# A scan and a quantized feed-forward on one core: Down handed out later, adds ahead of xl, x2 turned by chunks, products on zeros

## The chip, the cores and the metric

One core of one Trainium2 chip. The time is the device time of one execution of the whole kernel, in microseconds (us). Engines are named PE (TensorE, matrix products and transposes), DVE (VectorE), ACT (ScalarE), POOL (GpSimd) and SP (SyncE, which issues most DMAs).

## What is computed

The input x is 4 sequences of 512 tokens with 512 channels. First a selective scan (16 states a channel), then a norm, then a feed-forward with integer weights (inner size 1792), then a norm:

```python
xp = einsum('bld,rd->blr', x, x_proj_w)          # 16 for dt, 16 B, 16 C
dt = softplus(einsum('blr,dr->bld', xp[..., :16], dt_proj_w) + dt_proj_b)
dA, dBx = exp(dt[..., None] * A), dt[..., None] * B[:, :, None, :] * x[..., None]
h = dA_t * h + dBx_t                             # for every token t
y = einsum('bdn,bn->bd', h, C_t)                 # summed over the 16 states
x2 = layernorm(x + y + D * x)
hid = silu(x2 @ (gate_wq * gate_scale).T) * (x2 @ (up_wq * up_scale).T)
out = layernorm(x2 + hid @ (down_wq * down_scale).T)
```

## The kernel before

The 2048 tokens are cut into 8 units of 256 tokens (two chunks of 128). The program is a list of rounds written out for each engine, `rounds()`, and each round has 16 slots, one for each state n. Round r runs the 16 scans of unit r, and beside them the feed-forward of unit r-1; a piece of its Down projection and its last norm fall in round r+1. Round 8 has no scans, and round 9 holds the last norm of the last unit. A number of tables say in which slot an engine does what. Semaphores join the engines; each engine works strictly in its written order.

In slot s of round r:
- ACT writes exp(dt*A) of the next state into one of two banks `psE` (`exps`, four activations, L484). POOL multiplies dBx for the state after that (`dBx_of`, L669). DVE runs the scan over 128 channels x 1024 (`scan`, L772).
- PE transposes h of the slot before to token order (`h_to_tok`, eight records, L360), each chunk into its own bank `psH0`, `psH1`, which the add of the slot before must have emptied. DVE multiplies by C and adds (`add`, L786, two a slot). In slot 0 the adds of the last state of the unit come first, then the statistics of the first norm (L791 to L800), POOL's power (`rstd_1`, L685) and ACT's `norm1` (L522), which gives x2 in `acc`.
- In slot 1 PE transposes x2 to channel order (`x2_to_chan`, L405). The values, times 2048, are split in two fp16 parts: ACT writes the high part `xh` (`high_x`, L528), DVE the rest `xl` (`low_x`, L805). PE multiplies gate and up weights by both (`tile`, L372): eight products of 256 columns for a tile, three tiles a slot from slot 2 to 10 (`TILES_AT`).
- The products of the hidden values go to `stage` and, again in two parts, to `hp`. Down (`down`, L424) takes 56 products of 512 columns, which `DOWN_AT` hands out to slots 12 to 15 and to 16, which is slot 0 of the next round. DVE scales the result of each chunk (`scaled`, L826), POOL adds x2 (`plus_x2`, L698), and in slots 6 to 9 the second norm follows.
- For the unit two rounds ahead PE projects x in slot 0 (`project_x`, L380; only 48 of the 128 output columns are used) and makes dt in slot 2 (`dt_raw`, L396, which has 17 rows). ACT copies the results out (`take_xp`, `take_c`, `take_z`) and runs `softplus` in slot 13. Rounds 6 and 7 have no unit to project for. In round 0 projections stand in slots 1, 3, 10, 12, and the softplus of unit 2 in slot 0 of round 1.
- In round 0 ACT also converts the integer weights to fp16 (`convert`, L570), one block in each of slots 0 to 12.

Everything on PE that is not h or `psE` shares two banks `psF`; `psum_uses` writes down the order of uses, and a use waits until the use before the last has been read (`fill`, `emptied`). The order of DVE's work in slot 1 is the part that the change turns around:

```python
                    if ffn and s == 1:
                        low_x(r - 1, 0)
                        low_x(r - 1, 1)
                    if 1 <= j < NS * NU and s != 0:
                        add(j - 1, 0)
                        add(j - 1, 1)
```

Of the kernel before, what the change touches and what calls it, by code (L numbers as in the profile page):

```python
# [4 lines left out]
P = 128  # L5
# [35 lines left out]
DOWN_AT = {12: (0, 8), 13: (8, 20), 14: (20, 33), 15: (33, 46), 16: (46, 56)}  # L41
# [7 lines left out]
SOFTPLUS_AT[1, 0] = 2  # L49
SOFTPLUS_AT.update({(q - 2, 13): q for q in range(3, NU)})  # L50

# [3 lines left out]
NORM2_AT = {8: 0, 9: 1}  # L55

# [16 lines left out]
def psum_uses():  # L73

    order = []
    for r in range(NU + 1):
        ffn = r >= 1
        for s in range(NS):
# [4 lines left out]
            if (r, s) in DT_AT:  # L83
                order += [("dt", DT_AT[r, s], 0), ("dt", DT_AT[r, s], 1)]
            if ffn:
                order += [(kind, r - 1, t // 2) for kind, t in tiles_at(r, s) if t % 2 == 0]
# [10 lines left out]
def build(nc, x_d, xc_d, A_log, Dw, xproj, dtw, dt_b, wg, gs, wu, us, wd, dscale, identity, out):  # L97
    ctx = ExitStack()
    with ctx:
# [178 lines left out]
        def _(sp):  # L278
# [46 lines left out]
            for r, scans, ffn, ends, setup in rounds():  # L325
                for s in range(NS if r <= NU else 13):
                    if scans and s % 2 == 0 and r * 8 + s // 2 + 4 < 8 * NU:
                        b_pair(r * 8 + s // 2 + 4)
                    if r == 0:
                        load_weights(s + NST)  # L330
# [14 lines left out]
        def _(pe):  # L345
            def fill(*use):
                n = USE_NO[use]
                if n >= 2:
# [105 lines left out]
            for r, scans, ffn, ends, setup in rounds():  # L454
                for s in range(NS if r <= NU else 2):
                    j = NS * r + s - 1
                    if 0 <= j < NS * NU:
                        h_to_tok(j, 0)
                        h_to_tok(j, 1)
                    if (r, s - 1) in XP_AT:  # L460
                        c_to_tok(XP_AT[r, s - 1], F[bank("xp", XP_AT[r, s - 1], 0)])
                    if ends and s + NS in DOWN_AT:
                        down(r - 2, *DOWN_AT[s + NS])
                    if ffn and s == 1:
                        x2_to_chan(r - 1, 0)
# [3 lines left out]
                    if (r, s) in DT_AT:  # L469
                        dt_raw(DT_AT[r, s], 0)  # L470
                        dt_raw(DT_AT[r, s], 1)
                    if ffn:
# [6 lines left out]
        def _(act):  # L479
# [39 lines left out]
            def norm1(q):  # L519
                for c in range(UC):  # L520
                    act.wait_ge(ln1_nmr, q + 1)
# [436 lines left out]
```

## Time and profile before

| what | value |
|---|---|
| runs | median 627.57 us of 3 (627.52 to 630.41) |
| the profiled execution | 635.48 us, of which the span in the profile is 633.7 us |
| mean granted clock of PE | 0.893 of 2.4 GHz |
| busy share of the span | DVE 85%, PE 82%, POOL 76%, ACT 72% |

The profiled execution is one execution, 1.3% above the median of the runs. In the rows below, times are us from the start of the span. A timeline row gives start, length, engine, line, operation, output and inputs, how many instructions were merged, and in brackets how long the engine had been idle before and what ended that.

### The profile page before, as it was taken

The page shows a single profiled execution, that of the slowest core. Times are in us where ns is not written, and L with a number is a line of the kernel's source. Part 1 is how long each engine was busy: PE and PEld are TensorE (multiplying, and loading weights), DVE is VectorE, ACT ScalarE, POOL GpSimd, SP SyncE. Part 2 cuts the span into 40 slices and gives each one's busy share as a digit, 9 for nine tenths or more (in the row PEclk, how much of TensorE's full clock was granted, in tenths as well). Part 3 has the DMA queues.
Part 4 walks back from the last instruction along what each step waited for, and adds up shares of the span by engine and source line. Part 5 has one row for each costly group of instructions (what it writes and reads, how often), then busy time and mean ns, then how long its engine had stood idle before and what let it go on. Part 6 is the DMA issues. An engine that isn't in the chain of part 4 may idle for free.

```text
span 633.7 us, 10530 instructions
## 1 busy us (share of the span) xinstructions
PE 521.6 (82%) x3495; PEld 388.8 (61%) x3495; DVE 536.6 (85%) x616; ACT 453.6 (72%) x896; POOL 484.8 (76%) x430
## 2 busy tenths in 40 slices
PE   6747579979797879879798779889697869877895
PEld 4434458754596448755596447765586448744772
DVE  3879977899799997999889997999999989997132
ACT  4798765985589955995489955996489646981341
POOL 2787758697969979797969979797989977892052
PEclk9655667999699997999699997999699989999899
DMA  7968012001221012011211012020111110000000
GB/s 222 391 228 304 35 42 77 24 28 34 68 68 51 33 35 96 23 67 34 69 68 50 34 36 68 18 67 34 34 35 51 33 34 35 30 5 1 1 35 34
DMA packets 22920, 41.69 MB, mean 66 GB/s; under 512 B 3265, under 2 KB 7617, under 8 KB 22866
## 3 DMA queue, kind: packets, MB, share of 16 engines
q1 hardware_dynamic: 21776, 40.85, 19.3%
q8 instruction: 28, 0.46, 0.3%
q10 hardware_dynamic: 1090, 0.17, 0.1%
q14 instruction: 26, 0.21, 0.1%
HBM read 36.68 MB, written 4.33 MB: 65 GB/s over the span
## 4 chain that ended last, share of the span: by engine, by line
PE 40%; ACT 35%; issue 11%; DVE 9%; POOL 3%; DMA 2%; SPq 0%; DVEq 0%; POOLq 0%; ACTq 0%
PE psF L372 16%; ACT psE L484 15%; PE psH L360 10%; PE psF L424 7%; ACT sg L538 4%; ACT L484 3%; ACT sg L545 3%; DVE h L772 3%; PE psF L396 3%; ACT L545 3%; ACT hp L560 3%; DVE acc L786 2%; POOL hp L708 2%; PE psF L405 1%; DVE stage L820 1%
## 5 line engine op out<-in xcount | busy, mean ns | idle before, releaser
L669 POOL TENSOR_TENSOR dBx<-u_chan,Bb 128x1024 f32<-128x1024 f32 x126 | 297.5, 2362 | 12.1 <-DVE h L772 8.1
L772 DVE TENSOR_TENSOR_SCAN h<-psE,dBx 128x1024 f32<-128x1024 f32 x128 | 292.3, 2284 | 16.5 <-issue 7.9
L484 ACT ACTIVATE psE<-dt_chan,A 128x255 f32<-128x255 f32 x512 | 211.7, 466 | 18.1 <-DVE h L772 17.8
L360 PE MATMUL psH<-ident,h 128*128 128x128 f32 x1024 | 157.1, 298 | 65.3 <-DVE acc L786 49.1
L786 DVE SCALAR_TENSOR_TENSOR acc<-psH,C_tok,acc 128x512 f32<-128x512 f32 x240 | 167.2, 739 | 25.9 <-PE psH L360 25.7
L360 PEld LDWEIGHTS psH<-ident,h 128*128 128x128 f32 x1024 | 127.2, 153 | 93.5 <-DVE h L772 60.9
L372 PE MATMUL psF<-xh,wu 128*128 128x256 f16 x448 | 115.1, 296 | 24.0 <-DVE stage L820 14.1
L372 PE MATMUL psF<-xl,wu 128*128 128x256 f16 x448 | 114.4, 295 | 0.0
L424 PE MATMUL psF<-wd,hp 128*128 128x512 f16 x448 | 103.6, 379 | 2.5 <-POOL hp L708 2.0
L372 PE MATMUL psF<-xh,wg 128*128 128x256 f16 x448 | 102.0, 275 | 3.7 <-ACT sg L538 2.1
L372 PE MATMUL psF<-xl,wg 128*128 128x256 f16 x448 | 101.9, 275 | 0.0
L708 POOL TENSOR_TENSOR hp<-stage,hp 128x512 f16<-128x512 f32 x56 | 64.3, 1161 | 20.6 <-ACT hp L560 20.4
L424 PEld LDWEIGHTS psF<-wd,hp 128*128 128x128 f16 x448 | 42.7, 98 | 50.3 <-POOL hp L708 4.9
L372 PEld LDWEIGHTS psF<-xh,wu 128*128 128x128 f16 x448 | 47.4, 106 | 41.0 <-DVE stage L820 16.1
L538 ACT ACTIVATE sg<-psF,gs_sb 128x256 f32<-128x256 f32 x112 | 46.3, 466 | 21.4 <-PE psF L372 21.3
L372 PEld LDWEIGHTS psF<-xl,wu 128*128 128x128 f16 x448 | 47.4, 106 | 8.3
L372 PEld LDWEIGHTS psF<-xh,wg 128*128 128x128 f16 x448 | 44.2, 99 | 11.1 <-ACT sg L538 4.0
L372 PEld LDWEIGHTS psF<-xl,wg 128*128 128x128 f16 x448 | 44.2, 99 | 5.3
L820 DVE SCALAR_TENSOR_TENSOR stage<-psF,us_sb,sg 128x256 f32<-128x256 f32 x70 | 30.5, 479 | 19.6 <-PE psF L372 19.6
L560 ACT CAST hp<-stage 128x512 f16<-128x512 f32 x56 | 33.8, 615 | 6.5 <-DVE stage L820 6.2
L554 ACT ACTIVATE stage<-psF,us_sb 128x256 f32<-128x256 f32 x42 | 17.6, 472 | 26.5 <-PE psF L372 26.5
L685 POOL TENSOR_TENSOR rstd<-ve,neg_half 128x2 f32<-128x2 f32 x8 | 5.7, 713 | 40.2 <-DVE nm L800 40.2
(96 smaller groups left out, 471.2 us busy)
## 6 DMA issues: line engine op xcount, KB each, us to landing
Bb<-B_rows SPq DMA_DIRECT2D x63, 256.0 KB, 3.2
x_chan<-in_x_chan SPq DMA_DIRECT2D x8, 512.0 KB, 4.3
x_tok<-in_x SPq DMA_DIRECT2D x8, 512.0 KB, 5.1
out_y<-yb SPq DMA_DIRECT2D x16, 256.0 KB, 2.0
stage<-in_wg SPq DMA_DIRECT2D x2, 896.0 KB, 8.9
stage<-in_wu SPq DMA_DIRECT2D x2, 896.0 KB, 8.5
hp<-in_wg SPq DMA_DIRECT2D x2, 896.0 KB, 8.0
hp<-in_wu SPq DMA_DIRECT2D x2, 896.0 KB, 8.4
```

The lines of the kernel that those rows point to most:

```text
L360: last = nc.tensor.transpose(H[c][:, k * P:(k + 1) * P], h[:, j % 4, k, c * P:(c + 1) * P], ident[:])
L372: last = nc.tensor.matmul(ps[:, i * TU:(i + 1) * TU], w16[:, k, t * P:(t + 1) * P], part[:, k, :], start=(k == 0 and part is xh), stop=(k ...
L424: last = nc.tensor.matmul(F[bank("down", q, c)][:], hp[:, part, t, c * P:(c + 1) * P], wd16[:, t, :], start=n in (0, 2 * OT), stop=stop)
L484: nc.scalar.activation(E[:, j % 2, k, 1:TU], dt_chan[:, q % 3, k, 1:TU], ACT.Exp, scale=A[:, k, n:n + 1]).then_inc(dA_ready, 1)
L538: nc.scalar.activation(sg[:, t, :], F[f][:, i * TU:(i + 1) * TU], func, scale=gs_sb[:, t:t + 1]).then_inc(g_set, 1)
L545: nc.scalar.activation(both, both, ACT.Silu).then_inc(silu_set, 1)
L560: nc.scalar.copy(hp[:, 0, 2 * p:2 * p + 2, :], hf[:, p]).then_inc(hh_set, 1)
L669: nc.gpsimd.tensor_tensor(dBx[:, j % 4], u_chan[:, q % 2], Bb[:, j // 2 % 4, j % 2:j % 2 + 1, :].to_broadcast([P, KC, TU]), ALU.mult).then ...
L708: nc.gpsimd.tensor_tensor(hp[:, 1, 2 * p:2 * p + 2, :], hf[:, p], hp[:, 0, 2 * p:2 * p + 2, :], ALU.subtract).then_inc(hl2_set, 1)
L772: nc.vector.tensor_tensor_scan(h[:, j % 4].rearrange("p k t -> p (k t)"), E[:, j % 2].rearrange("p k t -> p (k t)"), dBx[:, j % 4].rearran ...
L786: nc.vector.scalar_tensor_tensor(acc[:, q % 3, c, :], H[c][:], C_tok[:, q % 3, c, n:n + 1], prior, ALU.mult, ALU.add).then_inc(acc_done, 1)
L820: nc.vector.scalar_tensor_tensor(hf[:, p, i, :], F[f][:, i * TU:(i + 1) * TU], us_sb[:, t:t + 1], sg[:, t, :], ALU.mult, ALU.mult).then_in ...
```

## The change

`DOWN_AT` hands out 7, 11, 11, 11 products of Down in slots 12 to 15 and 16 in slot 0 of the next round, where it was 8, 12, 13, 13 and 10. In slot 1 DVE runs both adds before both `low_x`. `x2_to_chan`, `high_x` and `low_x` work on one chunk of tokens with all four blocks of channels, where they worked on two blocks with both chunks; so the first can begin when the first chunk is normed. PE does Down and the first chunk ahead of `c_to_tok`, and ACT runs `norm1` ahead of `take_xp`. In rounds 6 and 7 four products on a tile of zeros stand in slots 0 and 2 (`IDLE_AT`), and two in slots 0 and 2 of round 8 (`keep_warm`). In round 0 the 13 conversions skip slots 4, 5 and 13, and the softplus of unit 2 moves to slot 13. In round 8 the first norm goes chunk by chunk, and the last x2 is added by DVE.

```diff
-DOWN_AT = {12: (0, 8), 13: (8, 20), 14: (20, 33), 15: (33, 46), 16: (46, 56)}
+DOWN_AT = {12: (0, 7), 13: (7, 18), 14: (18, 29), 15: (29, 40), 16: (40, 56)}
...
-SOFTPLUS_AT[1, 0] = 2
+SOFTPLUS_AT[0, 13] = 2
...
+CONVERT_AT = (0, 1, 2, 3, 6, 7, 8, 9, 10, 11, 12, 14, 15)
...
+IDLE_AT = tuple((r, s) for r in (NU - 2, NU - 1) for s in (0, 2))
...
-                if n >= 2:
+                if n >= 2 and USES[n - 2][0] != "idle":
...
-            def x2_to_chan(q, p):
-                ps = fill("x2T", q, p)
-                for i in (0, 1):
-                    k = 2 * p + i
-                    for c in range(UC):
-                        pe.wait_ge(x2_set, 2 * q + c + 1)
-                        last = nc.tensor.transpose(ps[:, i * TU + c * P:i * TU + (c + 1) * P],
-                                                   acc[:, q % 3, c, k * P:(k + 1) * P], ident[:])
+            def keep_warm():
+                for i in range(2):
+                    nc.tensor.matmul(E[:, 0, 0, :], warm[:, 0:P], warm[:], start=True, stop=True)
+
+            def x2_to_chan(q, c):
+                ps = fill("x2T", q, c)
+                pe.wait_ge(x2_set, 2 * q + c + 1)
+                for k in range(KC):
+                    last = nc.tensor.transpose(ps[:, k * P:(k + 1) * P], acc[:, q % 3, c, k * P:(k + 1) * P], ident[:])
                 last.then_inc(x2T_ps, 1)
...
+                    if ends and s + NS in DOWN_AT:
+                        down(r - 2, *DOWN_AT[s + NS])
+                    if r == NU and s in (0, 2):
+                        keep_warm()
+                    if ffn and s == 1:
+                        x2_to_chan(r - 1, 0)
                     if (r, s - 1) in XP_AT:
                         c_to_tok(XP_AT[r, s - 1], F[bank("xp", XP_AT[r, s - 1], 0)])
-                    if ends and s + NS in DOWN_AT:
-                        down(r - 2, *DOWN_AT[s + NS])
                     if ffn and s == 1:
-                        x2_to_chan(r - 1, 0)
                         x2_to_chan(r - 1, 1)
...
+                    if (r, s) in IDLE_AT:
+                        ps = fill("idle", r, s)
+                        for i in range(4):
+                            nc.tensor.matmul(ps[:, 0:TU], warm[:, 0:P], warm[:], start=True, stop=True)
...
-            def high_x(q, p):
+            def high_x(q, c):
                 wait(act, up_ps, PAIRS * q)
-                act.wait_ge(x2T_ps, 2 * q + p + 1)
-                nc.scalar.activation(xh[:, 2 * p:2 * p + 2, :].rearrange("p k t -> p (k t)"), F[bank("x2T", q, p)][:], ACT.Copy,
-                                     scale=X_UP).then_inc(xh_set, 1)
+                act.wait_ge(x2T_ps, 2 * q + c + 1)
+                nc.scalar.activation(xh[:, :, c * P:(c + 1) * P], F[bank("x2T", q, c)][:].rearrange("p (k t) -> p k t", k=KC),
+                                     ACT.Copy, scale=X_UP).then_inc(xh_set, 1)
...
+                    if ffn and s == 1:
+                        norm1(r - 1)
                     if (r, s - 1) in XP_AT:
                         take_xp(XP_AT[r, s - 1], F[bank("xp", XP_AT[r, s - 1], 0)])
                     if ffn and s == 1:
-                        norm1(r - 1)
+                        high_x(r - 1, 0)
                     if (r, s - 1) in XP_AT:
                         take_c(XP_AT[r, s - 1], F[bank("xp", XP_AT[r, s - 1], 0)])
                     if ffn and s == 1:
-                        high_x(r - 1, 0)
                         high_x(r - 1, 1)
...
+            def rstd_1_last(c):
+                n = NU + c
+                pool.wait_ge(ln1_nm, n)
+                nc.gpsimd.tensor_tensor(rstd[:, c:c + 1], ve[:, c:c + 1], neg_half[:, 0:1], ALU.pow).then_inc(ln1_rstd, 1)
+                pool.wait_ge(ln1_rstd, n)
+                nc.gpsimd.tensor_tensor(nmr[:, c:c + 1], nm[:, c:c + 1], rstd[:, c:c + 1], ALU.mult).then_inc(ln1_nmr, 1)
...
+            def last_chunk(c):
+                q = NU - 1
+                scaled(q, c)
+                dve.wait_ge(ds_done, 2 * q + c + 1)
+                nc.vector.tensor_tensor(yb[:, q % 2, c, :], yb[:, q % 2, c, :], acc[:, q % 3, c, :], ALU.add).then_inc(y_set, 1)
+                ln2(q, c)
...
+                    if r == NU and s == 0:
+                        for c in range(UC):
+                            add(j - 1, c)
+                            ln1_stats(r - 1, c)
+                            ln1_moments_last(c)
...
+                    if 1 <= j < NS * NU and s != 0:
+                        add(j - 1, 0)
+                        add(j - 1, 1)
                     if ffn and s == 1:
                         low_x(r - 1, 0)
                         low_x(r - 1, 1)
-                    if 1 <= j < NS * NU and s != 0:
-                        add(j - 1, 0)
-                        add(j - 1, 1)
```

PE's order from slot 14 of round 3 to slot 2 of round 4, before (h is the transposed state, wd the weights of Down, xw those of the x projection, acc holds x2, dtin is the input of dt):

```order
L424 MATMUL psF<-wd,hp 128x512 x13
L360 MATMUL psH<-ident,h 128x128 x8
L424 MATMUL psF<-wd,hp 128x512 x13
L360 MATMUL psH<-ident,h 128x128 x8
L424 MATMUL psF<-wd,hp 128x512 x10
L380 MATMUL psF<-x_chan,xw 48x256 x4
L360 MATMUL psH<-ident,h 128x128 x8
L387 MATMUL psF<-ident,xp 128x32 x2
L405 MATMUL psF<-ident,acc 128x128 x8
L360 MATMUL psH<-ident,h 128x128 x8
L396 MATMUL psF<-dtin,dtw_sb 128x256 x4
```

The same stretch of PE after the change:

```order
L431 MATMUL psF<-wd,hp 128x512 x11
L366 MATMUL psH<-ident,h 128x128 x8
L431 MATMUL psF<-wd,hp 128x512 x11
L366 MATMUL psH<-ident,h 128x128 x8
L431 MATMUL psF<-wd,hp 128x512 x16
L386 MATMUL psF<-x_chan,xw 48x256 x4
L366 MATMUL psH<-ident,h 128x128 x8
L413 MATMUL psF<-ident,acc 128x128 x4
L393 MATMUL psF<-ident,xp 128x32 x2
L413 MATMUL psF<-ident,acc 128x128 x4
L366 MATMUL psH<-ident,h 128x128 x8
L402 MATMUL psF<-dtin,dtw_sb 128x256 x4
```

Six products moved from slots up to 15 into slot 0, and the eight transposes of x2 are now four and four, around the two of C.

DVE's order in slots 0 to 2 of round 4, before (ve and nm end the statistics of the norm, h is a scan, yb the scaled Down):

```order
L800 TENSOR_SCALAR nm<-mv 128x2
L772 SCALAR_TENSOR_TENSOR h<-psE,dBx 128x1024
L826 TENSOR_TENSOR yb<-psF,ds_bc 128x512
L772 SCALAR_TENSOR_TENSOR h<-psE,dBx 128x1024
L805 SCALAR_TENSOR_TENSOR xl<-psF,xh 128x512 x2
L786 SCALAR_TENSOR_TENSOR acc<-psH,C_tok,x_tok 128x512 x2
L772 SCALAR_TENSOR_TENSOR h<-psE,dBx 128x1024
```

And after:

```order
L825 TENSOR_SCALAR nm<-mv 128x2
L797 SCALAR_TENSOR_TENSOR h<-psE,dBx 128x1024
L860 TENSOR_TENSOR yb<-psF,ds_bc 128x512
L797 SCALAR_TENSOR_TENSOR h<-psE,dBx 128x1024
L811 SCALAR_TENSOR_TENSOR acc<-psH,C_tok,x_tok 128x512 x2
L839 SCALAR_TENSOR_TENSOR xl<-psF,xh 128x4x128 x2
L797 SCALAR_TENSOR_TENSOR h<-psE,dBx 128x1024
```

The two adds have changed places with the two xl, and xl has another shape.

## Rows read from the trace of the kernel before

**Rows 1.** The page: busy time of DVE, PE's granted clock in 40 slices.
```profile
PE 521.6 (82%) x3495; PEld 388.8 (61%) x3495; DVE 536.6 (85%) x616; ACT 453.6 (72%) x896; POOL 484.8 (76%) x430
...
PEclk9655667999699997999699997999699989999899
```
**Rows 2.** Waits: engine, line waited for, us in total, times, longest.
```profile
DVE acc L786 <- PE psH L360: 25.7, 15, 4.8
```
**Rows 3.** Timeline of DVE, slots 0 to 3 of round 4.
```profile
297.45 1.41 DVE L786 SCALAR_TENSOR_TENSOR acc<-psH,C_tok,acc 128x512 f32<-128x512 f32 x2 [0.66 <-PE psH L360]
...
300.55 2.29 DVE L772 TENSOR_TENSOR_SCAN h<-psE,dBx 128x1024 f32<-128x1024 f32 x1
...
305.61 1.29 DVE L805 SCALAR_TENSOR_TENSOR xl<-psF,xh 128x512 f16<-128x512 f32 x2
306.81 1.40 DVE L786 SCALAR_TENSOR_TENSOR acc<-psH,C_tok,x_tok 128x512 f32<-128x512 f32 x2
...
318.52 1.41 DVE L786 SCALAR_TENSOR_TENSOR acc<-psH,C_tok,acc 128x512 f32<-128x512 f32 x2 [4.61 <-PE psH L360]
```
**Rows 4.** Timeline of DVE: slot 3 of rounds 1 and 2, slot 8 of round 4.
```profile
103.12 1.41 DVE L786 SCALAR_TENSOR_TENSOR acc<-psH,C_tok,acc 128x512 f32<-128x512 f32 x2 [3.83 <-PE psH L360]
...
175.00 1.41 DVE L786 SCALAR_TENSOR_TENSOR acc<-psH,C_tok,acc 128x512 f32<-128x512 f32 x2 [4.77 <-PE psH L360]
...
337.32 2.29 DVE L772 TENSOR_TENSOR_SCAN h<-psE,dBx 128x1024 f32<-128x1024 f32 x1 [1.21 <-POOL dBx L669]
```
**Rows 5.** Timeline of PE, slots 0 and 2 of round 4.
```profile
299.94 1.93 PE L380 MATMUL psF<-x_chan,xw 128*48 128x256 f32 x8
...
307.70 1.94 PE L360 MATMUL psH<-ident,h 128*128 128x128 f32 x8 [2.46 <-DVE acc L786]
309.57 3.78 PE L396 MATMUL psF<-dtin,dtw_sb 17*128 17x256 f32 x8
```
**Rows 6.** Windows of PE: us, busy (instructions), granted clock, DMA share, GB/s.
```profile
282.00:284.00 2.00, 1.20 (x6) 1.00 0.00 0
...
306.00:308.00 2.00, 0.30 (x2) 0.78 0.12 43
```
**Rows 7.** The chain that ended last: start, us, what.
```profile
1.08 6.50 PE psF L431 x16
7.58 1.87 PE psH L380 x8
...
294.17 2.81 PE psF L424 x13
...
313.35 4.69 PE psF L372 x24
...
318.92 2.62 PE psF L372 x24
...
592.95 21.13 PE psF L372 x192
```
**Rows 8.** Timeline of PE, slots 3 and 4 of round 0.
```profile
28.78 2.00 PE L396 MATMUL psF<-dtin,dtw_sb 17*128 17x256 f32 x8
32.50 1.94 PE L360 MATMUL psH<-ident,h 128*128 128x128 f32 x8 [1.71 <-DVE acc L786]
```
**Rows 9.** Timeline of DVE, slot 1 of round 7.
```profile
519.10 1.40 DVE L805 SCALAR_TENSOR_TENSOR xl<-psF,xh 128x512 f16<-128x512 f32 x2 [0.90 <-ACT xh L528]
```
**Rows 10.** Timeline of ACT, slot 1 of round 1.
```profile
90.45 1.28 ACT L484 ACT_TABLE_LOAD   x1
```
**Rows 11.** Timeline of ACT and DVE, slots 4 to 6 of round 0.
```profile
38.92 1.67 ACT L570 CAST wg<-stage 128x1792 f16<-128x1792 int32 x1
...
43.65 2.29 DVE L772 TENSOR_TENSOR_SCAN h<-psE,dBx 128x1024 f32<-128x1024 f32 x1 [3.33 <-issue]
```
**Rows 12.** Timeline of POOL, the add of the last x2.
```profile
626.98 1.26 POOL L698 TENSOR_TENSOR yb<-yb,acc 128x512 f32<-128x512 f32 x1 [4.78 <-DVE yb L826]
```
**Rows 13.** Timeline of ACT, slot 3 of round 4.
```profile
316.97 0.84 ACT L554 ACTIVATE stage<-psF,us_sb 128x256 f32<-128x256 f32 x2 [3.00 <-PE psF L372]
```

More of the change, by code:

```diff
@@ L84, in psum_uses @@
                 order += [("dt", DT_AT[r, s], 0), ("dt", DT_AT[r, s], 1)]
+            if (r, s) in IDLE_AT:
+                order += [("idle", r, s)]
             if ffn:
@@ L328, in _ @@
                         b_pair(r * 8 + s // 2 + 4)
-                    if r == 0:
-                        load_weights(s + NST)
+                    if r == 0 and s in CONVERT_AT:
+                        load_weights(CONVERT_AT.index(s) + NST)
                     if r == 0 and s == 1:
@@ L639, in _ @@
                         first_decay(r + 1)
-                    if r == 0:
-                        convert(s)
+                    if r == 0 and s in CONVERT_AT:
+                        convert(CONVERT_AT.index(s))
         @block.gpsimd
@@ L730, in _ @@
                     j = NS * r + s
-                    if ffn and s == 1:
+                    if ffn and scans and s == 1:
                         rstd_1(r - 1)
+                    if r == NU and s == 1:
+                        rstd_1_last(0)
+                        rstd_1_last(1)
                     if j + 2 < NS * NU:
@@ L738, in _ @@
                         carries(r, 12, 16)
-                    if ends and s in PLUS_AT:
+                    if ends and r <= NU and s in PLUS_AT:
                         plus_x2(r - 2, PLUS_AT[s])
@@ L800, in ln1_moments, with ln1_moments_last, low_x @@
                 nc.vector.tensor_scalar(nm[:], mv[:, :, 0], -1.0, None, ALU.mult).then_inc(ln1_nm, 1)
-            def low_x(q, p):
+            def ln1_moments_last(c):
+                q = NU - 1
+                dve.wait_ge(ln1_st, 2 * q + c + 1)
+                wait(dve, x2_set, 2 * q)
+                nc.vector.bn_aggr(mv[:, c, :], st[:, c, :]).then_inc(ln1_mv, 1)
+                dve.wait_ge(ln1_mv, 2 * q + c + 1)
+                nc.vector.tensor_scalar(ve[:, c:c + 1], mv[:, c, 1:2], EPS, None, ALU.add)
+                nc.vector.tensor_scalar(nm[:, c:c + 1], mv[:, c, 0:1], -1.0, None, ALU.mult).then_inc(ln1_nm, 1)
+            def low_x(q, c):
                 wait(dve, up_ps, PAIRS * q)
-                dve.wait_ge(xh_set, 2 * q + p + 1)
-                nc.vector.scalar_tensor_tensor(xl[:, 2 * p:2 * p + 2, :].rearrange("p k t -> p (k t)"), F[bank("x2T", q, p)][:], X_UP,
-                                               xh[:, 2 * p:2 * p + 2, :].rearrange("p k t -> p (k t)"),
-                                               ALU.mult, ALU.subtract).then_inc(xl_set, 1)
+                dve.wait_ge(xh_set, 2 * q + c + 1)
+                nc.vector.scalar_tensor_tensor(xl[:, :, c * P:(c + 1) * P],
+                                               F[bank("x2T", q, c)][:].rearrange("p (k t) -> p k t", k=KC), X_UP,
+                                               xh[:, :, c * P:(c + 1) * P], ALU.mult, ALU.subtract).then_inc(xl_set, 1)
             def pair_h(q, p):
@@ L863, in apply_consts @@
                 dve.wait_ge(scales_set, 1)
-            PAIR_AT = {9: 0, 10: 2, 11: 4, 12: 6}
+            PAIR_AT = {9: (0,), 10: (2,), 11: (4,), 12: (6,)}
             nc.vector.memset(E[:, 1, :, 0:1], 0.0)
@@ L894, in _ @@
                     j = NS * r + s
-                    if ffn and s == 0:
+                    if r == NU and s == 0:
[3 more added lines that the diff above has]
+                            ln1_moments_last(c)
+                    if ffn and scans and s == 0:
                         add(j - 1, 0)
@@ L902, in _ @@
                         scan(j)
-                    if ffn and s == 15:
+                    if ffn and scans and s == 15:
                         scaled(r - 1, 0)
-                    if ends and s == 0:
+                    if ends and scans and s == 0:
                         scaled(r - 2, 1)
+                    if r == NU and s == 0:
+                        scaled(r - 2, 1)
+                    if r == NU and s == 15:
+                        last_chunk(0)
+                        last_chunk(1)
+                    if 1 <= j < NS * NU and s != 0:
+                        add(j - 1, 0)
+                        add(j - 1, 1)
                     if ffn and s == 1:
@@ L909, in _ @@
                         low_x(r - 1, 1)
-                    if 1 <= j < NS * NU and s != 0:
-                        add(j - 1, 0)
-                        add(j - 1, 1)
                     if ffn and scans and s in PAIR_AT:
-                        pair_h(r - 1, PAIR_AT[s])
+                        for p in PAIR_AT[s]:
+                            pair_h(r - 1, p)
                     if r == NU and 4 <= s < 4 + PAIRS:
                         pair_h(r - 1, s - 4)
-                    if ends and s in LN2_AT:
+                    if ends and r <= NU and s in LN2_AT:
                         ln2(r - 2, LN2_AT[s])
```

4 lines of the change are left out of this document (3 added, 1 removed).

## Prediction, written before the changed kernel was run

> **What bounds the kernel now.** I read the page first. DVE is the busiest engine, 85% of the span, and the PEclk row drops to 6 or 7 once in every round [rows 1]. So a round (about 71 us) is set by DVE's own work plus its holes. The view of waits gives the largest hole: the adds wait 25.7 us in all for PE's transposes of h [rows 2]. The timeline of DVE places it. In round 4 there is 0.66 us before the last adds of the unit, then 4.61 us in slot 3 [rows 3]; rounds 1, 2, 3 and 5 have the slot-3 wait too, with 3.83, 4.77, 3.50 and 3.50 us (the first two in [rows 4]). PE's timeline shows why: in slot 2 of round 4 PE is idle 2.46 us, because its transposes wait for an add that DVE runs behind both xl; then they take 1.94 us, and the dt products 3.78 us [rows 5], and the granted clock in that stretch reads 0.78, the mean of a part at 2.4 GHz and a part at 1.2 GHz [rows 6]. The first 24 products of the up projection take 4.69 us there against 2.62 us one slot later [rows 7]. The transposes that DVE waits for stand behind all of it. After them DVE runs 3.50 us a slot.
>
> Times in round 4 are given below as "rel", us after the first scan of the round, at 300.55 now [rows 3].
>
> **Change 1: Down handed out later.** A Down product takes 2.81/13 = 0.216 us [rows 7]. In slot 14 PE is held for POOL's last piece of hp until 291.6 and then has 7 products, 8 transposes (0.87) and 13 products before the last transposes, which end at 297.7; DVE's add waits 0.66 for them. Now it is 3 and 11, so 6 products or 1.3 us less. The waits of 0.24, 0.81, 0.66 and 0.80 us at this place in rounds 2 to 5 go: **2.5 us**. In return slot 0 has 16 products, 3.5 us, and the x projection, 1.93 us [rows 5], behind the last transposes (end 297.2, held by the bank of the add ahead): on a round start that is now 299.9 they end at rel 0.7 and 2.65. DVE's scaling of Down, at rel 2.2, needs only the products. The next transposes start at rel 2.65 instead of 2.34 and end at 3.55; the add that needs them comes at 5.0. No cost.
>
> **Change 2: adds ahead of xl, x2 turned by chunks.** The adds of slot 1 run at rel 5.0 to 6.3 and free the first bank at 5.65, so PE's transposes start at 5.75 instead of 7.15 (307.70): 1.4 us. The second chunk of x2 needs a bank that ACT's copy of C frees, and that copy now stands behind the first xh: I get the second xh done at rel 6.1 and the exponentials for the third scan at 7.65, where it wants them at 7.6: 0.1 us a round lost. xl is later by 1.3 us; the dt products wait for it, to rel 7.05 and 7.95 only. The up tiles wait for ACT's copies of dt behind eight exponentials, to about 9.8. At 2.4 GHz their 24 products take 2.62 us [rows 7], the transposes of slot 3 start at 12.4, and DVE wants them at 13.4. So with the clock up, the slot-3 wait is zero. The copies change their shape (four runs of 128 for one of 512), of which no row tells: the bounds are no cost and twice their length, which on DVE (0.69 us each, twice a round) is 1.4 us a round. I take none, being nearer to the same 512 elements a partition.
>
> **The clock** is the open term. If it fell again ahead of the slot-2 transposes, everything behind them would be as slow as now and only start 1.4 us earlier: 2.7 of the average 4.1 us would stay in each of rounds 2 to 5. With idle pieces of at most 0.9 us ahead of the dt products in place of 2.46, I expect it up through the transposes. But the dt products use 17 of 128 rows, and in round 0 the clock fell behind them though PE was hardly idle: 2.00 us for dt, so 2.4 GHz, and 1.94 us for the next transposes, so 1.2 GHz [rows 8]. In some rounds, then, it will fall at rel 8.5 to 11, during or behind dt: the 24 products take up to 2.1 us more and the transposes up to 0.9, against a slack of 1.0: 0.4 to 2.0 us of wait. I take 1.0 a round as the mean over rounds that hold and rounds that don't. The term is 4.77 + 3.50 + 4.61 + 3.50 = 16.4, less 4.0 and the 0.4 lost above: **12.0 us**.
> The Trainium skill, page "TensorE: Matmul & The Clock Gate", section "HAM oscillation — how this bites in real kernels", says that it is long idle gaps between bursts of matmuls that bring PE back to half rate. By that rule the clock would hold in all four rounds, and the sum would be that of the first rival; the row of round 0 speaks against it.
>
> **Slot 8.** DVE waits 1.21 us in round 4 [rows 4], and 0.93, 0.93 and 0.94 in the other three, for exponentials behind ACT's table loads. ACT waits for PE's tiles before that, and PE is some 0.4 us earlier against DVE where the clock holds: 1.6 us over four rounds then, **1.0 us** in the mixture.
>
> **Rounds 6 and 7** have no projections of x; products on zeros stand in their place. Their waits in DVE's timeline are 0.47, 0.56, 0.56, 0.93 and 0.81, 0.90, 0.89 (the second of round 7 in [rows 9]). Zeros do bring the clock up: 16 at the start take 6.50 us, or 0.41 each, slow, and the projection behind them is fast [rows 7]. Four of them cost 1.9 us ahead of the tiles and end at rel 9.0, before the 9.8 of the rounds above. All goes but 0.5 a round at slot 8: 5.1 - 1.0 = **4.1 us**.
>
> **Round 1.** The softplus leaves slot 0, so the exponentials behind xh need no table load (1.28 us) [rows 10]; the adds come ahead of xl, and the slot-2 transposes follow the turned x2 at rel 7.0 instead of 8.7 (91.97). PE is slow all through, before and after. The wait of 3.83 shrinks with it: **1.7 us**.
>
> **Round 0.** The cast at 38.92 stands between softplus and the exponentials for which DVE waits 3.33 us [rows 11]. Without it the wait is 1.65 shorter. But a softplus with its two loads (3.6 us) now stands in slot 13: following ACT's row of work I get the last exponentials of the unit at 75.6 where the scan wants them at 74.0. **0.1 us** is left.
>
> **The end.** Chunk 0 is normed while chunk 1 is added, zeros fill PE, and the 16 Down products end at 581.8, before the second chunk is normed (583.0). Both are turned by 583.8, xl is there at 585.3 instead of 587.1, and the first 16 products run in 1.75 us instead of 3.46. Behind them PE has no hole in 21.13 us of products [rows 7] and in Down's 12.1. That is 3.6 us. POOL's add of 1.26 us [rows 12] becomes one on DVE (0.69, as its other operations on 512) with one hand-over less: 0.8 us. Together **4.4 us**.
>
> **Sum:** 2.5 + 12.0 + 1.0 + 4.1 + 1.7 + 0.1 + 4.4 = 25.8. The profiled execution took 635.5 us (span 633.7), the median of the runs is 627.6, so the profile is 8 us slower, and a plain run may have slightly smaller waits. I take the difference as it is: 627.6 - 25.8 = **601.8 us**.
>
> **Rivals.**
> - *The clock holds everywhere.* The fourfold 1.0 is not lost and slot 8 gives 1.6: 30.4 us, **597.2**. For it: every idle piece gets short. Against: the dt row of round 0.
> - *It falls where it did.* 2.7 us stay in four rounds instead of 1.0, and slot 8 gives nothing: 25.8 - 6.8 - 1.0 = 18.0, **609.6**. For: PE is still idle in three pieces around the turned x2. Against: from 282 to 284 PE is busy 1.20 of 2.00 us and the clock stays at 1.00 [rows 6].
> - *DVE's time is lost again at slot 8.* ACT's work from the norm to silu would set the round, DVE would arrive earlier only to wait; the 4.4 of the end and 3.6 from slots of other rounds remain, 8 us: **619.6**. For: that wait is there in all seven rounds. Against: in round 4 ACT itself waits 3.00 us for PE in slot 3 [rows 13], so it moves with PE.
> - *Slower.* Slots 12 to 15 hold 40 products instead of 46. If the clock fell for that, the 16 of slot 0 would take 6.9 us and the x projection 3.7, and DVE, which wants the next transposes at rel 5.0, would wait 4.3 us ahead of the 2.7 in slot 3: 7.0 against 4.7 now on the mean of rounds 2 to 5, and 3.4 more in each of rounds 6 and 7. 4 x 2.3 + 6.8 - 6.2 of the end and round 1 = +9.8: **637**. It decides if the clock is down by the middle of slot 15. PE is busy 2.00 of 2.00 us there now, so I give it little.
>
> **How the numbers follow.** Forecast 0.50, clock holds 0.17, falls where it did 0.20, lost at slot 8 0.07, slower 0.04, no visible change (reshaped copies at their worst price, and the clock as before) 0.02. From 594 to 613, the first three with about 3 us for the profile's distance from plain runs, holds about 0.85. 0.5% (3 us) is about what a measurement of this kernel can tell from no change. Faster 0.93, same 0.03, slower 0.04.
>
> **What would show it.** In DVE's timeline no wait before the last adds of a unit; adds directly behind the second scan of a round; a slot-3 wait under 2 us in rounds 2 to 5 and near none in some. PEclk low only from the dt products on, and full in rounds 6, 7 and 8. In round 0 a wait of about 1.7 before the seventh scan and a new one before the sixteenth. If the low level begins before the slot-2 transposes, the second rival is right; if slot 8 waits 3 us or more, the third. If these are right and the sum is off, it is round 0 or the reshaped copies.

## The result and the profile after

The changed kernel takes 611.07 us (median of 4 runs, 610.76 to 612.35), the kernel before 628.99 us beside it (4 runs, 627.52 to 630.66). The ratio is 0.9718, with a 95% interval of 0.9683 to 0.9754: 2.8% faster, 17.9 us, where 25.8 were forecast. The profiled execution has a span of 609.1 us and took 610.85, as the median; it is 24.6 us shorter than the profiled span of before.

The page of the changed kernel, busy times and granted clock (compare [rows 1]): DVE does the same work in less time, 89% of the span, and from round 2 on PEclk reads 8 or 9, with one 7, where 6 and 7 stood once a round.

```profile
PE 512.2 (84%) x3535; PEld 381.8 (63%) x3535; DVE 539.2 (89%) x620; ACT 452.7 (74%) x896; POOL 482.6 (79%) x430
...
PEclk8655678999899998999899897999999999989998
```

The view of waits for the changed kernel (us in total, times, longest), against 25.7 us in [rows 2]:

```profile
DVE acc L811 <- PE psH L366: 8.5, 13, 2.3
```

DVE's timeline in slots 0 to 3 of a round, here round 3 (answers to [rows 3]):

```profile
217.30 1.41 DVE L811 SCALAR_TENSOR_TENSOR acc<-psH,C_tok,acc 128x512 f32<-128x512 f32 x2 [0.15 <-PE psH L366]
...
220.40 2.29 DVE L797 TENSOR_TENSOR_SCAN h<-psE,dBx 128x1024 f32<-128x1024 f32 x1
...
225.38 1.39 DVE L811 SCALAR_TENSOR_TENSOR acc<-psH,C_tok,x_tok 128x512 f32<-128x512 f32 x2
226.68 1.28 DVE L839 SCALAR_TENSOR_TENSOR xl<-psF,xh 128x512 f16<-128x512 f32 x2
228.50 2.29 DVE L797 TENSOR_TENSOR_SCAN h<-psE,dBx 128x1024 f32<-128x1024 f32 x1 [0.54 <-POOL dBx L690]
...
235.45 1.41 DVE L811 SCALAR_TENSOR_TENSOR acc<-psH,C_tok,acc 128x512 f32<-128x512 f32 x2 [1.17 <-PE psH L366]
```

The adds run from 4.98 us after the first scan, ahead of xl. The wait before the last adds is 0.15 us, the one in slot 3 is 1.17, and there is a new one, 0.54 us before the third scan. xl takes 0.68 us each in its new shape, where it took 0.69. PE's timeline of the same stretch (answers to [rows 5]):

```profile
217.75 3.62 PE L431 MATMUL psF<-wd,hp 128*128 128x512 f16 x16
221.30 1.93 PE L386 MATMUL psF<-x_chan,xw 128*48 128x256 f32 x8
...
225.51 0.66 PE L413 MATMUL psF<-ident,acc 128*128 128x128 f32 x4 [0.59 <-ACT C_tok L512]
226.25 1.29 PE L366 MATMUL psH<-ident,h 128*128 128x128 f32 x8
227.47 1.99 PE L402 MATMUL psF<-dtin,dtw_sb 17*128 17x256 f32 x8
230.58 0.40 PE L378 MATMUL psF<-xh,wu 128*128 128x256 f16 x1 [1.12 <-ACT dt_chan L520]
234.82 1.04 PE L366 MATMUL psH<-ident,h 128*128 128x128 f32 x8
```

The slot-2 transposes start at 5.85 us after the first scan (5.75 forecast, 7.15 before), and both they and dt run at 2.4 GHz. Behind dt PE is idle 1.12 us, and the clock falls, as the windows of PE show (us, busy and instructions, granted clock, DMA share, GB/s):

```profile
226.00:228.00 2.00, 1.88 (x12) 1.00 0.10 34
228.00:230.00 2.00, 1.46 (x7) 1.00 0.00 0
230.00:232.00 2.00, 1.42 (x7) 0.62 0.02 4
232.00:234.00 2.00, 2.00 (x12) 0.52 0.59 85
```

The table has the time from first scan to first scan of each round, in the profiles of four kernels (e1 is a second profile of the kernel before; e9 and e11 are experiments below). It is worked out from the starts of DVE's scans; the column of round 7 ends with the last scan, and the last column but one is the time behind it. Before the first scan stand another 15.5 to 16.5 us.

| us | round 0 | 1 | 2 | 3 | 4 | 5 | 6 | 7 | end | span |
|---|---|---|---|---|---|---|---|---|---|---|
| before | 66.7 | 73.6 | 72.6 | 71.1 | 72.7 | 70.9 | 69.0 | 62.8 | 57.7 | 633.7 |
| before again (e1) | 66.4 | 70.5 | 71.3 | 72.2 | 71.6 | 71.0 | 67.3 | 61.7 | 57.6 | 625.7 |
| changed | 67.2 | 68.2 | 68.9 | 68.8 | 68.8 | 69.9 | 65.9 | 60.8 | 54.4 | 609.1 |
| changed, xl first (e9) | 67.1 | 72.2 | 72.4 | 71.5 | 71.8 | 71.5 | 67.7 | 63.2 | 54.3 | 627.2 |
| best (e11) | 64.0 | 66.3 | 66.9 | 66.9 | 67.2 | 67.3 | 65.9 | 60.8 | 54.3 | 595.3 |

Every round but the first is shorter. Round 0 is 0.5 us longer: the two waits below are for exponentials; the first was 3.33 us [rows 11], the second is new. (The second row names POOL, but ACT's four exponentials start at 74.03 and take 1.67 us, to the start of this scan.)

```profile
41.75 2.29 DVE L797 TENSOR_TENSOR_SCAN h<-psE,dBx 128x1024 f32<-128x1024 f32 x1 [1.75 <-issue]
...
75.79 2.29 DVE L797 TENSOR_TENSOR_SCAN h<-psE,dBx 128x1024 f32<-128x1024 f32 x1 [1.66 <-POOL dBx L684]
```

### The profile page after: what moved, and what is told of

Read it like the earlier page. It is cut to its first block, busy times and chain, and to the rows that moved or that the text cites. A ratio compares the mean times of both kernels' runs of the same rounds, so it can differ in the third digit from the quotient of the medians.

```text
span 609.1 us, 10613 instructions
## 1 busy us (share of the span) xinstructions
PE 512.2 (84%) x3535; PEld 381.8 (63%) x3535; DVE 539.2 (89%) x620; ACT 452.7 (74%) x896; POOL 482.6 (79%) x430
## 4 chain that ended last, share of the span: by engine, by line
ACT 39%; PE 35%; issue 13%; DVE 9%; DMA 2%; POOL 1%; SPq 0%; DVEq 0%; ACTq 0%; POOLq 0%
ACT psE L498 17%; PE psF L378 15%; PE psH L366 8%; PE psF L431 5%; ACT L498 4%; DVE acc L811 4%; ACT sg L552 4%; ACT sg L559 3%; ACT L559 3%; PE psF L386 2%; ACT hp L574 2%; DVE stage L854 2%; DVE h L797 1%; DMA x_chan<-in_x_chan 1%; ACT L526 1%
## 5 line engine op out<-in xcount | busy, mean ns | idle before, releaser
L366 PE MATMUL psH<-ident,h 128*128 128x128 f32 x1024 | 154.5, 292 | 45.9 <-DVE acc L811 40.0
L366 PEld LDWEIGHTS psH<-ident,h 128*128 128x128 f32 x1024 | 122.8, 150 | 77.4 <-DVE h L797 52.6
L378 PE MATMUL psF<-xh,wu 128*128 128x256 f16 x448 | 111.2, 290 | 29.7 <-DVE stage L854 14.3
L378 PE MATMUL psF<-xl,wu 128*128 128x256 f16 x448 | 110.9, 289 | 0.0
L378 PE MATMUL psF<-xh,wg 128*128 128x256 f16 x448 | 100.5, 273 | 2.8 <-ACT sg L552 2.1
L378 PE MATMUL psF<-xl,wg 128*128 128x256 f16 x448 | 100.4, 272 | 0.0
L536 ACT ACTIVATE acc<-acc,nmr,rstd 128x512 f32<-128x512 f32 x16 | 12.3, 807 | 42.2 <-POOL nmr L702 30.9
```

The costliest lines, as they stand in the source:

```text
L366: last = nc.tensor.transpose(H[c][:, k * P:(k + 1) * P], h[:, j % 4, k, c * P:(c + 1) * P], ident[:])
L378: last = nc.tensor.matmul(ps[:, i * TU:(i + 1) * TU], w16[:, k, t * P:(t + 1) * P], part[:, k, :], start=(k == 0 and part is xh), stop=(k ...
```

## The experiments

Each is timed against the kernel before in the same job; before had medians of 627.8, 631.3 and 632.4 us in the three jobs. The changed kernel was timed in none of them, so a difference from its 611.07 us is one between jobs.

**e1: the kernel before once more**, with no edit.

> The kernel before, unchanged, to see how its executions differ. Theory A: the profiled execution of before (635.5 us) was an outlier against its own plain runs (627.5 to 630.7), because the clock's falls came at unlucky places; another profile will have a span near 627 and smaller waits in slot 3 (3.5 us rather than 4.8). Theory B: profiling always costs about 7 us with this kernel; the new profile has a span near 634 again.

Measured: 627.88 us (12 runs), but single runs lie between 626.6 and 635.9, and those of the 17 runs beside it between 626.8 and 636.3. The second profile has a span of 625.7 us, 8.0 less than the first, of a program that is the same to the instruction. DVE's timeline of round 1 has a slot-3 wait of 2.49 us where the first profile had 3.83 [rows 4]:

```profile
99.30 1.41 DVE L786 SCALAR_TENSOR_TENSOR acc<-psH,C_tok,acc 128x512 f32<-128x512 f32 x2 [2.49 <-PE psH L360]
```

So theory A: the profiled execution of before was at the long end of its own runs, though no outlier, since 5 of these 29 runs take over 635 us. By the table rounds 1, 2, 6 and 7 make up 7.2 of the 8 us, and in rounds 6 and 7 the waits ahead of xl and in slot 3 are mostly absent. A's "3.5 rather than 4.8" holds for round 2 (3.50 after 4.77) and round 4 (3.50 after 4.61); round 3 went the other way (4.59 after 3.50).

**e2: the kernel before with the adds first.**

```diff
+                    if 1 <= j < NS * NU and s != 0:
+                        add(j - 1, 0)
+                        add(j - 1, 1)
                     if ffn and s == 1:
                         low_x(r - 1, 0)
                         low_x(r - 1, 1)
-                    if 1 <= j < NS * NU and s != 0:
-                        add(j - 1, 0)
-                        add(j - 1, 1)
```

> The kernel before with one edit, the adds ahead of xl in slot 1. Theory A (this is the carrier): PE's slot-2 transposes start 1.4 us earlier and idle less ahead of it, the clock stays up longer, the slot-3 waits of rounds 2 to 5 shrink from 4.1 to about 1.5: 10 to 12 us faster. Theory B (the chunks and Down's hand-out are needed as well): only the 1.4 us a round, the clock falls where it did: 6 to 7 us faster.

Measured: 613.34 us, ratio 0.9752 (0.9701 to 0.9804), 14.4 us faster than before beside it: more than both theories gave. Three moved lines give 14.4 of the 17.9 us of the whole change. In its profile the slot-3 waits of rounds 2 to 5 are none, 2.30, none and 2.30 us, so every second round has none. In rounds 2 and 4 the granted clock reads 1.00 throughout; in 3 and 5 it falls during the dt products, which take 2.66 us in round 3, although PE goes from them straight to the up products.

**e3: the changed kernel with the old hand-out of Down.**

```diff
-DOWN_AT = {12: (0, 7), 13: (7, 18), 14: (18, 29), 15: (29, 40), 16: (40, 56)}
+DOWN_AT = {12: (0, 8), 13: (8, 20), 14: (20, 33), 15: (33, 46), 16: (46, 56)}
```

> The changed kernel with the old hand-out of Down (8, 12, 13, 13, 10). Theory A: the waits before the last adds of a unit come back, 0.5 us in each of rounds 2 to 8: 2.5 to 3.5 us slower than the changed kernel. Theory B: the longer Down in slot 0 is what holds the clock through slot 1; without it the slot-3 waits grow too: 8 us or more slower.

Measured: 610.85 us (608.9, 608.9, 612.8 and 613.5), ratio 0.9709 (0.9653 to 0.9765), the same as the changed kernel. Both theories failed. DVE's timeline of round 3 has the wait before the last adds back, 0.82 us, but the new one before the third scan is gone:

```profile
217.22 1.41 DVE L811 SCALAR_TENSOR_TENSOR acc<-psH,C_tok,acc 128x512 f32<-128x512 f32 x2 [0.82 <-PE psH L366]
...
228.00 2.29 DVE L797 TENSOR_TENSOR_SCAN h<-psE,dBx 128x1024 f32<-128x1024 f32 x1
```

The hand-out buys 0.67 us and pays 0.54 for it: 16 products and the x projection end later in slot 0, and all that leads to the exponentials of slot 2 with them. The second xh is done 6.46 us after the first scan of the round in the changed kernel and 6.05 in e3.

**e4: the changed kernel without the zeros.** Taken out: `IDLE_AT` is empty, and both `keep_warm` go.

> The changed kernel without the products on zeros in rounds 6, 7 and 8. Theory A: the clock falls in slots 0 to 2 of these rounds; the waits that come back are about 1 us in each of rounds 6 and 7 (in before 1.1 and 0.9 ahead of xl and in slot 3) and 2 us at the start of round 8, 3 to 5 us slower than the changed kernel. Theory B: the zeros do nothing, since adds ahead of xl and the chunks already close the gaps: within 1 us.

Measured: 612.67 us, ratio 0.9729 (0.9679 to 0.978), 1.6 us above the changed kernel, which the intervals don't separate. By the profile the time is in the end, 55.9 us behind the last scan instead of 54.4: without zeros the chain has 3.50 us for the first 16 gate products, at a clock that falls to 0.50, with them 1.92 at 1.00. In rounds 6 and 7 only 0.4 us comes back. The first row is of e4, the second (its own fence) of the changed kernel, both from the chain that ended last:

```profile
565.14 3.50 PE psF L378 x16
```

```profile
564.74 1.92 PE psF L378 x16
568.91 21.14 PE psF L378 x192
```

So the zeros work in round 8, and hardly matter in 6 and 7: without them the clock falls around slot 2 of round 6 and holds in round 7, and DVE loses 0.2 us in each.

**e5: ACT's copy of C ahead of the first xh.**

```diff
-                    if ffn and s == 1:
-                        high_x(r - 1, 0)
                     if (r, s - 1) in XP_AT:
                         take_c(XP_AT[r, s - 1], F[bank("xp", XP_AT[r, s - 1], 0)])
                     if ffn and s == 1:
+                        high_x(r - 1, 0)
                         high_x(r - 1, 1)
```

> The changed kernel with ACT's copy of C ahead of the first xh, as in the kernel before. The changed kernel has a new wait of 0.54 us before the third scan of rounds 2 to 5 and 0.61 in round 1. Theory A: it comes from ACT, the exponentials stand behind the second xh, which waits for a bank that the copy of C frees; the copy 0.5 us earlier takes the wait away: 2 to 2.7 us less over five rounds in the profile. Theory B: POOL's dBx, which ends at nearly the same time, holds the scan, and then at most 0.2 us a round goes, under 1 us in all.

Measured: 608.28 us (607.7 to 609.1; the changed kernel 610.8 to 612.4), ratio 0.9642 (0.9589 to 0.9694). The wait before the third scan is 0.23 us in rounds 2 to 5 and 0.35 in round 1, so 0.31 a round of the 0.54 is gone: ACT's order made more than half of it, and what is left ends together with POOL's dBx. That is theory A for the cause, but only 1.5 us over the five rounds. The profile is 3.2 us shorter, since in round 1 the clock did not fall this time, and with the slot-3 wait gone that round is 1.9 us shorter (66.3). In the changed kernel ACT shows the order of things, copy of C behind the first xh, second xh behind a wait for the transposes:

```profile
224.78 0.60 ACT L542 ACTIVATE xh<-psF 128x512 f16<-128x512 f32 x1 [0.82 <-PE psF L413]
225.28 0.18 ACT L512 COPY C_tok<-psF 128x32 f32<-128x32 f32 x1
226.26 0.60 ACT L542 ACTIVATE xh<-psF 128x512 f16<-128x512 f32 x1 [0.81 <-PE psF L413]
226.76 3.25 ACT L498 ACTIVATE psE<-dt_chan,A 128x255 f32<-128x255 f32 x8
```

**e6: the changed kernel with dt over 128 rows.** The weights of dt get 111 rows of zeros, and the input tile 128 rows, the new ones filled with ones as the 17th was; number and length of the products stay.

```diff
-        dtw_sb = sb("dtw_sb", [RK + 1, D])
+        dtw_sb = sb("dtw_sb", [P, D])
...
-        dtin = sb("dtin", [RK + 1, TU])
+        dtin = sb("dtin", [P, TU])
...
+            nc.vector.memset(dtw_sb[:], 0.0).then_inc(dtw_zero, 1)
```

> The changed kernel with the dt products over all 128 rows (17 as before, the rest zeros), same number and length of products. Theory A: it is the few rows of the dt products that let the clock fall behind them, though PE is busy; with 128 rows the clock holds, the waits in slot 3 of rounds 1 to 5 (1.22, 1.22, 1.17, 0.89, 2.29) go and rounds 2 to 5 take about 67.3 us instead of 68.8 to 69.9: 5 to 7 us faster than the changed kernel. Theory B: what counts is PE's idle pieces between slots 1 and 2, or simply its busy time: no difference within 1 us.

Measured: 602.61 us (601.9 to 603.1), ratio 0.9553 (0.9492 to 0.9615): 8.5 us less than the changed kernel. Theory A, and by more than it gave. The slot-3 waits of all five rounds are gone. PE's timeline and windows in round 3:

```profile
221.76 1.29 PE L367 MATMUL psH<-ident,h 128*128 128x128 f32 x8
222.92 1.99 PE L403 MATMUL psF<-dtin,dtw_sb 128*128 128x256 f32 x8
226.08 0.28 PE L379 MATMUL psF<-xh,wu 128*128 128x256 f16 x1 [1.16 <-ACT dt_chan L521]
228.71 1.04 PE L367 MATMUL psH<-ident,h 128*128 128x128 f32 x8
```

```profile
222.00:224.00 2.00, 1.97 (x13) 1.00 0.00 2
224.00:226.00 2.00, 0.92 (x5) 1.00 0.00 0
226.00:228.00 2.00, 1.92 (x18) 1.00 0.01 4
```

The dt products take 1.99 us as in the changed kernel, PE is idle 1.16 us behind them where it was 1.12, and the clock stays up, in all of rounds 1 to 5. So it is neither PE's busy time nor this idle piece that made the difference, but the rows. The waits at slot 8 shrink too, to 0.60, 0.60, 0.88 and 0.60 us in rounds 2 to 5, from 0.93, 0.93, 1.21 and 0.92.

**e7: the changed kernel with round 0 as before** (`CONVERT_AT = tuple(range(13))`, `SOFTPLUS_AT[1, 0] = 2`).

> The changed kernel with round 0 as before (conversions in slots 0 to 12, softplus of unit 2 in slot 0 of round 1). Theory A: the new order of round 0 gains nothing; round 0 is 0.5 to 0.8 us shorter with the old one (66.4 to 66.7 against 67.2), and round 1 is up to 1.3 us longer for the table load: within 1 us of the changed kernel in all. Theory B: the load in round 1 is on the path in full and carries part of round 1's gain: 1.5 us or more slower.

Measured: 613.57 us, ratio 0.9724 (0.9669 to 0.9779), 2.5 us above the changed kernel. In the profile round 0 is 1.0 us shorter (66.3) and round 1 is 1.8 longer (70.0); round 4 is 1.5 us longer and round 5 1.0 shorter, where the clock falls at other places. Rounds 0 and 1 together cost 0.8 us, which fits theory A; the medians, taken in different jobs, fit B. This does not decide between them: that the new round 0 pays for itself in round 1 is shown by this profile, that it gains 1.5 us or more is not.

**e8: e5 and e6 together.**

> Both e5's and e6's edits on the changed kernel. Theory A for both: the two gains add up, 7 to 9 us faster than the changed kernel, rounds 2 to 5 near 66.8 us. If the clock is decided by idle pieces (B), this is e5 alone.

Measured: 602.42 us, ratio 0.9549 (0.9495 to 0.9603), no less than e6 alone. Rounds 2 to 5 take 67.0 to 67.6 us where e6 has 67.2 to 67.7; the 0.3 us a round is there in the waits (0.23 for 0.54), but the profile lost 2 us in round 0 (a wait of 1.10 instead of 0.65, and others), whose cause I did not follow. That is 8.6 us less than the changed kernel and inside the 7 to 9 of theory A, but by luck: e6 alone gave more than A had put down for it, and of e5's 3.2 us in the profile 1.9 are those of round 1, where e6 has the clock up already. So the two gains overlap, and e5's adds nothing that the medians show.

**e9: the changed kernel with xl ahead of the adds again.** The reverse of e2's edit.

> The changed kernel with xl ahead of the adds again, all else as changed. Theory A (the order of adds and xl carries the gain): PE's slot-2 transposes start 1.4 us later and idle again, the clock falls ahead of them: 10 us or more slower than the changed kernel, 621 to 627 us. Theory B (the parts overlap, and the chunks, the zeros and Down's longer slot 0 would have held the clock too): 3 to 6 us slower, up to 617 us.

Measured: 629.73 us (10 runs), before 632.35 beside it, ratio 0.9968 (0.9927 to 1.0008): theory A, and by more than it gave, 18.7 us above the changed kernel. Without the order of adds and xl, all other parts of the change together gain nothing that can be told. By the table they give 3.4 us in the end and nothing in rounds 1 to 5. Part of that is a loss of this mixture alone: the second xh comes late, and DVE waits 0.79 us for it ahead of the second xl, in rounds 2 to 5, which the kernel before does not have. PE's timeline in round 3 has the old hole, and DVE's the old wait in slot 3; the clock falls during dt here:

```profile
235.20 1.29 PE L366 MATMUL psH<-ident,h 128*128 128x128 f32 x8 [2.30 <-DVE acc L811]
236.41 3.48 PE L402 MATMUL psF<-dtin,dtw_sb 17*128 17x256 f32 x8
244.27 1.04 PE L366 MATMUL psH<-ident,h 128*128 128x128 f32 x8
```

```profile
233.70 0.69 DVE L839 SCALAR_TENSOR_TENSOR xl<-psF,xh 128x512 f16<-128x512 f32 x1 [0.79 <-ACT xh L542]
...
244.91 1.41 DVE L811 SCALAR_TENSOR_TENSOR acc<-psH,C_tok,acc 128x512 f32<-128x512 f32 x2 [3.51 <-PE psH L366]
```

**e10: the kernel before with dt over 128 rows** and nothing else.

> The kernel before with the dt products over 128 rows and nothing else. Theory A (the idle piece ahead of the slot-2 transposes makes the clock fall here, not dt): the clock still falls in every round, but comes back during dt and the first products, so that the slot-3 wait of 3.5 to 4.8 us shrinks to 2.5 to 3.5: 4 to 6 us faster than before, 622 to 624 us. Theory B (dt alone is to blame in both kernels): the slot-3 waits nearly vanish, 12 us or more faster, 615 us or less.

Measured: 615.84 us (614.2 to 616.3), ratio 0.9754 (0.9696 to 0.9811). The kernel before had 632.4 us beside it and 628 in the first job, so that is 12 to 16 us: the time of theory B, and A's 4 to 6 is wrong. The mechanism is neither's alone. PE's timeline and windows in round 4:

```profile
296.21 1.94 PE L361 MATMUL psH<-ident,h 128*128 128x128 f32 x8 [2.46 <-DVE acc L788]
297.94 2.60 PE L397 MATMUL psF<-dtin,dtw_sb 128*128 128x256 f32 x8
303.01 1.04 PE L361 MATMUL psH<-ident,h 128*128 128x128 f32 x8
```

```profile
296.00:298.00 2.00, 1.79 (x9) 0.50 0.00 0
298.00:300.00 2.00, 2.00 (x8) 0.66 0.04 8
300.00:302.00 2.00, 2.00 (x18) 1.00 0.35 75
```

Here the clock is down behind the hole of 2.46 us, as A has it, but transposes and dt bring it back before the up products start, and 1.23 us of wait is left in slot 3. So it is in round 2. In rounds 3 and 5 the same hole of 2.46 us stands ahead of the transposes, they take 1.29 us and dt 1.89, and the granted clock reads 1.00 throughout: no wait is left, as B has it (1.25, none, 1.23, none in rounds 2 to 5).

**e11: the best.** e8, and in round 0 the exponentials ahead of ACT's take-over of the x projection:

```diff
+                    if r == 0 and (r, s - 1) in XP_AT:
+                        exps(j + 1)
...
-                    if j + 1 < NS * NU:
+                    if j + 1 < NS * NU and not (r == 0 and (r, s - 1) in XP_AT):
```

> e8 (copy of C first, dt over 128 rows) with one more edit: in the two slots of round 0 in which ACT takes the x projection over, the exponentials go ahead of it. Theory A: DVE's waits there (1.11 and 0.7 to 1.1 us) are for exponentials that stand behind a take-over waiting for PE; they go, ACT has 1.6 us more lead for softplus in slot 13, and that wait (1.66) shrinks too: 2.5 to 3.5 us less than e8, 599 to 600 us. Theory B: the takes are late then and PE or POOL (dt, u) hold the scan instead: within 1 us of e8.

Measured: 598.92 us (597.1 to 600.0), ratio 0.949 (0.9441 to 0.954), 12.2 us less than the changed kernel. Round 0 takes 64.0 us; both waits at the take-overs are gone, and the one behind softplus is 1.01 us instead of 1.66. Theory A.

**e12: e11 with the old hand-out of Down.**

> e11 with the old hand-out of Down. Theory A: with the new hand-out DVE loses 0.15 before the last adds and 0.23 before the third scan, with the old one 0.5 to 0.8 before the last adds and nothing at the third scan: 1 to 3 us slower than e11. Theory B: the hand-out is neutral as in e3: within 1 us.

Measured: 599.34 us, ratio 0.9498 (0.9454 to 0.9542): the same as e11. The hand-out is neutral here too, theory B.

## Why the forecast was right, and where it was off

**The mechanism is the one forecast.** The order of adds and xl carries the change: alone it gives 14.4 us (e2), and without it the rest gives nothing measurable (e9). The steps came as written: transposes at 5.85 instead of 7.15, fast; dt fast; the clock down behind dt; a slot-3 wait left in each round. That was forecast as 1.0 a round over rounds 2 to 5, under 2 us and near none in some; it is 1.22, 1.17, 0.89 and 2.29, and none of them near none. In round 5 the clock falls as dt ends (1.00 from 366.5 to 367.0 us, 0.53 in the next half microsecond) and stays down about twice as long as in rounds 1 to 4, as long as in round 5 of before, and only 1.2 of the 3.50 us of wait go.

**The picture of before was that of one round.** The prediction took from round 4 that the hole of 2.46 us brings the clock down ahead of the slot-2 transposes [rows 5]. So it is in rounds 2 and 4 of that profile, with waits of 4.77 and 4.61 us. In rounds 3 and 5, with 3.50 us each, the clock holds through the same hole and falls during the dt products; the rows are of round 3 of before, timeline and window:

```profile
236.58 1.29 PE L360 MATMUL psH<-ident,h 128*128 128x128 f32 x8 [2.46 <-DVE acc L786]
237.79 2.79 PE L396 MATMUL psF<-dtin,dtw_sb 17*128 17x256 f32 x8
```

```profile
238.00:240.00 2.00, 2.00 (x8) 0.71 0.01 4
```

**The ground for the clock was the dt row of round 0, and it held.** I had written that PE "was hardly idle" there and that the dt products use 17 of 128 rows. The row itself has 1.71 us of idle time between dt and the transposes [rows 8], so it does not show which came first; windows of 1 us do (30 to 31 us: busy 0.79, clock 0.82, with dt ending at 30.78; 31 to 32: clock 0.50). e6 shows that it is the rows: same products, same length, 128 rows, and the clock stays. The Trainium skill's rule on idle gaps (page "TensorE: Matmul & The Clock Gate", section "HAM oscillation — how this bites in real kernels") would have given 597 us; the changed kernel does not follow it in rounds 1 to 5, where the clock fell behind 1.99 us of dt with PE 1.88 and 1.46 of 2.00 us busy, while e6 kept it with the same idle pieces. With the larger hole, 2.46 us in e10, it agrees in rounds 2 and 4 and not in 3 and 5, where the clock held.

**What the terms measured**, against the profile of before, in us (forecast, then measured from the table): round 0 +0.1, -0.5; round 1 1.7, 5.4; rounds 2 to 5 15.5, 10.8; rounds 6 and 7 4.1, 5.1; the end 4.4, 3.3. The start gave 0.5. The sum is 24.6 against 25.8.
- *Rounds 2 to 5* are 4.7 short. "No cost", at the end of the hand-out's paragraph, is the step that failed: the later projection makes 0.54 us of wait before the third scan, not 0.1, in four rounds (1.8; e3, which lacks it, shows whose it is, and e5 that ACT's order has a share of 0.31). The second xh is done at 6.46, where I had 6.1. The waits in slot 3 sum to 5.6 instead of 4.0 (1.6). Slot 8 did not move at all, 0.93, 0.93, 1.21, 0.92, where 1.0 was put down: PE was not ahead of DVE once the clock fell; in e6, where it doesn't fall, 1.3 us go there. Before the last adds 0.15 stays (0.6).
- *Round 1* was undersized because the profile of before held a very long one, with the clock down from slot 0 until behind the slot-3 wait; against e1 it gives 2.3. "PE is slow all through, before and after" was wrong as well: in the changed kernel the clock is up from the first microsecond of the round to behind dt, and the slot-2 transposes take 1.29 us and start 5.3 us after that scan, not 7.0.
- *Round 0*: the gain of 1.6 at the seventh scan and the loss of 1.66 at the sixteenth are as forecast. Missed was that the take-over of the projection of slot 10 holds the exponentials for the scan of slot 12, 0.71 us; the profile of before had 0.52 there, e1 nothing, and e11 takes it away.
- *Rounds 6 and 7*: the waits at slot 8, of which 0.5 a round was to stay, are gone.
- *The end*: the first 16 products take 1.92 us instead of 1.75, and xl is there only 1.3 us earlier, not 1.8; so scaled Down comes 0.8 us later than worked out.

**The size off is that of the baseline.** The sentence "I take the difference as it is" subtracted what a profile of 635.5 us holds from a median of 628. e1 shows the same program at 625.7: in that execution the clock falls at other places, and the changed kernel saves 16.6 us against it, near what the medians say (17.9). Against e1 rounds 2 to 5 give 9.5 us of the 15.5 forecast. The spread within before was seen in its three runs, 2.9 us, and not used.

**What was luck.** That the terms add up to 25.8 where the two profiles differ by 24.6: round 1 gave 3.7 us more than its term, rounds 2 to 5 4.7 less. And the time measured, 611.07, lies nearer to the second rival (609.6) than to my 601.8, but not for that rival's reason: its sign, a low clock before the slot-2 transposes, is in none of rounds 2 to 5. Only the wait of round 5 is near the 2.7 us that it left a round.

**What stays open.** Why round 0 of e8's profile is longer. Why the clock falls at other places from one execution to the next, and in e2 and e10 hurts only every second round. How many rows below 128 would do was not tried.

## What to carry to other kernels

When a wait for PE stands behind slow products, look first at what PE waited for before them: here one engine's order of two independent steps was worth 14 us, and without it all the other edits together nothing that could be told. Products that use few rows can leave the clock to fall though PE is busy; filled up with zeros they cost the same time and gave 8.5 us in the changed kernel and 12 or more in the one before. Where the clock is in play, look at more than one round before taking a mechanism from it. And a saving worked out in one profile should be set against a profile whose time is near the median, or be scaled down.

## What the runs showed of the hardware

- Eight records of products over 17 rows take 1.99 us, over 128 rows 1.99 us as well; behind the first the granted clock fell to 1.2 GHz, behind the second it stayed, in rounds 1 to 5 of the changed kernel and of e6. Not every such stretch has the fall: in rounds 2 and 4 of e2 it stayed up with 17 rows.
- A hole of 2.46 us on PE left the clock down behind it in rounds 2 and 4 of e10, and up in rounds 3 and 5.
- Products on zeros hold the clock in round 8 (16 products behind them in 1.92 us at 1.00, without them 3.50, down to 0.50).
- One program without any change ran from 626.5 to 636.5 us; its two profiles have the low clock at different places (mean granted clock 0.893 and 0.905).
- The copies of 512 elements in four runs of 128 (ACT 0.60, DVE 0.68 us) cost what those of 512 in one run did (0.60, 0.69).
